# Expert tiles begun from six routed batches and interleaved with the last two attention batches

**Trace summary.** The page is one execution under the profiler, slowest core; times in us unless marked ns, Lnnn a source line. Parts: engine busy times, 40 slices in busy tenths (PEclk is TensorE's granted clock), DMA queues, the critical chain, the costliest instruction groups (busy, mean ns, idle before and its releaser), DMA issues.

```text
span 697.6 us, 10415 instructions
## 1 busy us (share of the span) xinstructions
PE 524.6 (75%) x3562; PEld 423.7 (61%) x3562; DVE 414.6 (59%) x1005; ACT 278.3 (40%) x586; POOL 272.7 (39%) x384
## 2 busy tenths in 40 slices
PE   3276878888888988887652579999067898988866
PEld 2153545656565756564542479899056787877766
DVE  2443556757675766564424367976156787876642
ACT  2404454555546463615200247555022334333322
POOL 3606160736364545403022433432477544533200
PEclk9656989999999999989976699999679999999998
DMA  7500000010101010101000374444611011100000
GB/s 293 232 0 17 2 16 16 27 37 17 47 1 48 1 47 2 46 1 47 15 16 16 119 262 106 107 111 104 205 38 54 9 38 46 47 15 16 1 16 30
DMA packets 31347, 39.56 MB, mean 57 GB/s; under 512 B 9632, under 2 KB 27552, under 8 KB 30400
## 3 DMA queue, kind: packets, MB, share of 16 engines
q1 hardware_dynamic: 26016, 25.31, 10.9%
q0 software_dynamic: 4432, 9.33, 5.3%
q10 hardware_dynamic: 848, 4.26, 1.6%
HBM read 27.25 MB, written 11.51 MB: 56 GB/s over the span
## 4 chain that ended last, share of the span: by engine, by line
PE 54%; DVE 20%; ACT 11%; DMA 6%; issue 4%; POOL 3%; ACTq 2%; SPq 0%; DVEq 0%; POOLq 0%
PE bank_c L1301 5%; PE bank_s L1201 4%; ACT pT L705 3%; DVE nmx L909 3%; PE bank_p L1201 3%; PE bank_s L1332 3%; PE bank_g L1205 3%; PE bank_c L1205 3%; PE bank_c L1283 3%; PE bank_g L1207 2%; PE bank_c L1206 2%; PE bank_g L1206 2%; PE bank_c L1207 2%; DMA tb_x<-row_ids 2%; PE bank_p L1569 2%
## 5 line engine op out<-in xcount | busy, mean ns | idle before, releaser
L705 ACT ACTIVATE pT<-bank_s 128x512 f32<-128x512 f32 x128 | 69.5, 595 | 39.7 <-PE bank_s L1332 39.3
L909 DVE TENSOR_REDUCE nmx<-bank_c 128x2 f32<-128x512 f32 x80 | 55.1, 689 | 40.6 <-PE bank_c L1301 36.3
L568 POOL DMA_INDIRECT xt<-h_rows,tb_x x39 | 38.0, 975 | 64.1 <-DMA tb_x<-row_ids 56.2
L1301 PE MATMUL bank_c<-kT,qT 64*128 64x256 f32 x160 | 42.6, 348 | 25.0 <-DVE nmx L909 20.2
L472 POOL TENSOR_TENSOR rt<-raw,rope_sb 128x384 f32<-128x384 f32 x16 | 16.1, 1004 | 115.0 <-ACT raw L644 101.9
L1301 PEld LDWEIGHTS bank_c<-kT,qT 64*128 64x128 f32 x160 | 25.4, 198 | 49.2 <-DVE nmx L909 37.9
L850 DVE TENSOR_TENSOR mh_lo<-bank_s,mh_hi 128x512 fp32r<-128x512 f32 (+1 forms) x42 | 27.3, 651 | 37.0 <-ACT mh_hi L634 36.8
L1332 PE MATMUL bank_s<-qT,kT 64*128 64x512 f32 x128 | 36.9, 514 | 10.1 <-ACT pT L705 6.0
L577 POOL DMA_INDIRECT yg<-y_rows,row x32 | 31.5, 983 | 22.0 <-DMA y_rows<-yt 13.4
L1580 PE MATMUL bank_c<-w3q,fT_hi 128*128 128x256 f32 x96 | 27.3, 316 | 13.2 <-DVE fT_lo L850 13.2
L1283 PE MATMUL bank_c<-pT,vv 128*32 128x256 f32 x512 | 35.1, 393 | 1.3 <-ACT pT L705 1.2
(11 more groups left out here) (278 smaller groups left out, 1763.7 us busy)
## 6 DMA issues: line engine op xcount, KB each, us to landing
y_rows<-yt SPq DMA_DIRECT2D x39, 128.0 KB, 2.3
we_raw<-in_w_e SPq DMA_DIRECT2D x4, 1216.0 KB, 13.8
xL<-in_x SPq DMA_DIRECT2D x8, 256.0 KB, 3.0
xW<-in_x SPq DMA_DIRECT2D x8, 256.0 KB, 2.8
h_rows<-hB SPq DMA_DIRECT2D x8, 256.0 KB
x_mid<-xW SPq DMA_DIRECT2D x8, 256.0 KB, 2.2
xB<-x_mid SPq DMA_DIRECT2D x8, 256.0 KB, 4.2
out_y<-xB SPq DMA_DIRECT2D x8, 256.0 KB, 2.1
```

The costliest lines, as they stand in the source:

```text
L568: ops.indirect_dma_start(xt[i % 4][:, :], None, h_d[:, :], bass.IndirectOffsetOnAxis(ap=tb_x[:, i:i + 1], axis=0)).then_inc(m_in[i % 4], 16)
L705: ops.activation(probs(a, h, tc), bS[h], ACT.Exp).then_inc(a_exp, 1)
L909: ops.tensor_reduce(dst, first_bank(u).rearrange("p (st n) -> p st n", st=NT), AX.X, ALU.max, negate=True).then_inc(a_max, 1)
L1301: ins = nc.tensor.matmul(first_bank(u)[:, st * S:(st + 1) * S], qT[r, q0:q0 + P], kT[r, a * S:(a + 1) * S], start=True, stop=True)
```

**Starting point.**

- time, median of 3 runs: 705.36 us (703.39 to 705.97)
- span of the profiled execution, first to last instruction: 697.6 us
- median time less that span: 7.8 us
- PE busy: 524.6 us, 75% of the span
- DVE busy: 414.6 us, 59%
- ACT busy: 278.3 us, 40%
- POOL busy: 272.7 us, 39%

**Reference program.**

```python
x = x + attention0(layernorm(x))               # 16 heads, 8 kv heads, head size 16, rope, softmax
x = x + moe(layernorm(x))                      # below
x = x + attention1(layernorm(x))               # linear, per batch
x = x + ternary_mlp(layernorm(x))              # weights quantised to -1, 0, 1

def moe(X):                                    # X: 2048 rows of 256
    scores = sigmoid(X @ gate_w.T)             # 8 experts
    idx = top_2(scores + router_bias)
    w = scores[idx] / sum(scores[idx])
    y[e] = (silu(X @ W1[e]) * (X @ W3[e])) @ W2[e]        # 176 wide, for the two chosen experts
    shared = (silu(X @ sw1.T) * (X @ sw3.T)) @ sw2.T      # 352 wide, for all rows
    return sum_k(w[k] * y[idx[k]]) + shared
```

**Patch.** Three things are changed together.

1. The table is built three times (`table(0)`, `(1)`, `(2)`): from six, seven and eight routed batches. The first two hand out only tiles that are full by then for certain: 17 after six batches, 21 after seven (`full_tiles`), counted from the lowest possible number of full tiles. `taken` keeps how many tiles of each expert are handed out. Each table has its own offset between list and tile, so the rows at which results are found (`row`) take three offsets and two comparisons, with five products on POOL in place of one on DVE.
2. The last three steps of phase A are one string, `DRAIN`, in which S(6) (u) stands beside the end of A(7), and 14 slots of the tiles (M) among W(7) and S(7). X, Y, Z are the tables; G is where POOL fetches the first three tiles' rows and where PE waits for the expert weights. SP's order is written out to match: the row numbers of tiles 0 to 16 are loaded behind `h_rows` of batch 6, those of 17 to 20 behind `h_rows` of batch 7, the rest from tile 12 on.
3. What the tiles need moves out of the way of attention's buffers: the two PSUM banks `bank_c` and `bank_p` trade their parts in the tiles, buffers are laid out anew, and the loads of layer 1 are split. ACT issues `wb_raw`, `t12` and `rope1` (2.69 MB) behind the last piece of A(7) and `br_f` and `t3` (1.34 MB) in the first piece of `prep`, which is now in slot 17. Pieces of `prep` change places, and the splits of `wb_lo` go from DVE to POOL.

Rows of batches 6 and 7 in `h_rows` are first set to zero by one transfer at the start (512 KB), from a buffer that POOL now clears whole.

```diff
+TABLE_FROM = (0, full_tiles(6), full_tiles(7), NTILE)
+IDS_AT, AHEAD = 12, 3
+DRAIN = "AsAtAtAsAtsAssAsAwAsAwXAwAuAuAuAu" + "GTuTuTuYWMWMMWMSMSMSSMSMSZSMMMMMM"
...
         def phase_a(*streams):
+            *streams, table, ready, tiles = streams
...
-            for step in range(-1, BATCHES + 3):
+            last = BATCHES - 1
+            for step in range(-1, BATCHES):
...
+            drain = {"A": stream["A"](last), "t": stream["T"](last - 1), "T": stream["T"](last), "w": stream["W"](last - 1), "W": stream["W"](last),
+                     "s": stream["S"](last - 2), "u": stream["S"](last - 1), "S": stream["S"](last),
+                     "X": table(0), "Y": table(1), "Z": table(2), "G": ready(), "M": tiles}
+            for c in DRAIN:
+                next(drain[c])
...
+            mid_out(BATCHES - 3)
+            rows_out(BATCHES - 2)
+            table_ids(0, *TABLE_FROM[0:2])
+            mid_out(BATCHES - 2)
+            rows_out(BATCHES - 1)
+            table_ids(1, *TABLE_FROM[1:3])
             for i in range(NTILE):
-                if i + 8 < NTILE:
-                    load_ids(i + 8)
...
+                if i == 9:
+                    mid_out(BATCHES - 1)
+                if i == IDS_AT:
+                    table_ids(2, TABLE_FROM[2], TABLE_FROM[2] + 8)
+                if i >= IDS_AT and TABLE_FROM[2] + 8 + i - IDS_AT < NTILE:
+                    load_ids(TABLE_FROM[2] + 8 + i - IDS_AT)
+                rows_back(i)
...
-            ops.memset(pT[0][:, 0:ROWS // P], 0.0).then_inc(setup, 1)
+            ops.memset(pT[0][:, :], 0.0).then_inc(setup, 1)
...
+            def ready():
+                pool.wait_ge(a_qkv, at(BATCHES, NT, 0))
+                for i in range(AHEAD):
+                    fetch(i)
+                yield
...
+                for i in range(4):
+                    c = slice(i * 512, (i + 1) * 512)
+                    pool.wait_ge(q_hi, i + 1)
+                    ops.tensor_tensor(wb_lo[:, c], wb_raw[:, c], wb_hi[:, c].bitcast(F32), ALU.subtract).then_inc(q_lo, 1)
+                    yield
...
                 take(bC[0], uo[:, 512:1024], a_pv, at(b, 4, 4), a_u)
+                if b == BATCHES - 1:
+                    act.dma_start(wb_raw[:, :], w_b).then_inc(c_in["b1"], 16)
+                    act.dma_start(t12[:, :], tern12).then_inc(c_in["b2"], 16)
+                    act.dma_start(cs1[:, :], rope1).then_inc(c_in["b4"], 16)
...
+            def table(k):
+                a, n = TABLE_FROM[k], TABLE_FROM[k + 1] - TABLE_FROM[k]
...
+                link(ops.tensor_tensor(left, ntl, taken, ALU.subtract))
...
+                if k < 2:
+                    link(ops.tensor_scalar(st, st, -1.0, float(n), ALU.mult, ALU.add))
+                    link(ops.scalar_tensor_tensor(out=st, in0=st, scalar=0.0, in1=left, op0=ALU.max, op1=ALU.min))
+                    link(ops.tensor_tensor(taken, taken, st, ALU.add))
```

276 lines of the change are left out of this document (166 added, 110 removed).

**Predicted.** PE was taken as the bound in the tiles, but not in the 45.3 us from W(7) to the first expert product, which tiles would fill. -35.6 + 9.1 + 6 - 5.9 + 1 = -25.4 from 705.4 gave 680 us, range 669 to 692.

**After the run.** New time over old: 0.9758, so faster.

The changed kernel takes 687.86 us (median of 4 runs, 685.99 to 690.45) against 704.38 us for the kernel before (median of 4): a ratio of 0.9758, 95% interval 0.9728 to 0.9787, so 15 to 19 us less. I had said 680 us, in a range of 669 to 692. The direction, the range and most terms hold; the gain is 16.5 us where I had 25.4.

What follows compares the result with a forecast made beforehand.

Steps and rivals of the forecast that it cites:

- First expert product: From W(7) to the tiles: comes at 356.3 instead of 391.95, -35.6 us, bounds -42.4 and some -29.
- the first table: On DVE between batch 6's hB and bhT_lo: some 4.7 us, mostly hidden, bhT_lo ending at 330.7 instead of 330.0.
- S(6) inside A(7): On PE ahead of A(7)'s last scores: delays them, so W(7) starts at about 349.5, 3 us later than before.
- Among the tiles: First expert product to last tile matmul: moved work +9.1, third table +6, prep's hole -5.9, t3 +1 us.
- Moved work and third table: In the tiles: W(7)'s rest and S(7) add 9.1 us; third table's pause and low clock together add 6.
- prep: Among the tiles: the hole and its low clock go, -5.9 us; DVE's wait for t3 adds 1, between 0 and 5.
- POOL's splits: wb_lo's splits on POOL in prep: exceed a tile by perhaps 0.2 us in four slots, behind three tiles of lead; 0.
- Behind the tiles and at the start: Phase B unchanged, 207.7 us to the end; larger clearing and 512 KB of zeros at the start cost 0, at most 1.
- The collision: Rival, first tiles: ACT's 2.69 MB collides with row-number loads and gathers, first tiles wait 8 us more; 692 us, chance 0.14.
- Interleaving bound by waits: Rival, 14 slots among W(7) and S(7): a wait of about 2 us in each slot; 708 us, chance 0.05.
- the late start: Rival: tile 0's rows come late, tiles start no earlier than S(7) ends; about 694 us, chance 0.04.
- the tables are covered: Rival: DVE's tables cost PE little and S(6) is no hindrance, first expert product at 350; 670 us, chance 0.15.

Runs made afterwards that it cites:

- s6out: Against the changed kernel, S(6) taken out of A(7) and put behind its last piece, among T(7), as before; 687.03 us, ratio 0.9722 to the kernel before.
- split_scat: As split, and POOL issues batch 7's four scatters two and two, a tile's gather between them; 684.82 us, ratio 0.9662 to the kernel before.
- split: Against the changed kernel, each table cut into three pieces with other work between them; 689.64 us, ratio 0.9688 to the kernel before.
- noint: Against the changed kernel, no tile among W(7) and S(7), all 14 slots behind them and the third table; 703.54 us, ratio 0.9940 to the kernel before.
- ids2: Against the changed kernel, from tile 9 two row-number loads behind each tile's results, not eight in a row ahead; 687.21 us, ratio 0.9695 to the kernel before.

**Why the prediction was right in sign and 8 us too low.**

Working by the cut table, with the mean of two profiles on each side:

**First expert product, -35.6 forecast, -33.6 measured** (81.8 to 48.1 us from A(7)'s second half). The second table is right: 6.39 us from W(7) to the first expert product for 6.8 forecast, and the table itself took 4.0 (355.82 to 359.8). W(7) comes 5.8 us later than before, for 3 forecast. Half of that, 2.9, lies ahead of batch 6's hB, where I had said that nothing changes. W(6)'s products, in the kernel before and then in the changed one:

```profile
319.83:322.60 2.77, 2.77 (x30) 2.08 (x30) 0.94 (x2) 0.88 (x3) 0.00 (x0) 1.00 0.28 95
324.27:327.00 2.73, 2.73 (x12) 2.60 (x12) 0.00 (x0) 0.56 (x2) 0.00 (x0) 0.50 0.28 96
```

W(6) ran at a granted clock of 0.50 there in both profiles of the changed kernel and in six of the experiments', at 1.00 in both of before's and in four of the experiments'; up to that place the order of the work is the same in all the changed ones, so with that order it comes and goes with the execution. Whether the change makes it more frequent (8 of 12 profiles, against none of two) is not shown. The other 2.9, from hB to W(7), is the size I gave, but not in the parts I gave, so in that the figure is luck. S(6) does hold up the last scores: A(7)'s last copy ended 16.5 us behind hB, for 14.9 forecast and 8.4 before. But most of that comes back behind it. I put 1 us on the first table and 2 on S(6) inside A(7); S(6)'s place is worth 0.9 (s6out), and with the first table cut the way from hB to W(7) is 2.1 and 3.1 us shorter (split_scat, split). The changed kernel's DVE, in order of time, shows the table holding up the split: bhT_lo began at 335.50 without a pause ahead of it:

```profile
330.21 0.73 DVE L954 TENSOR_SCALAR hB<-xW,ffn_mv,ffn_rs 128x256 f32<-128x256 f32 x2 [1.18 <-POOL ffn_rs L522]
...
335.50 0.69 DVE L940 TENSOR_TENSOR bhT_lo<-bank_g,bhT_hi 128x512 fp32r<-128x512 f32 x1
```

Its ACT had bhT_hi ready at 334.35:

```profile
333.75 0.60 ACT L719 ACTIVATE bhT_hi<-bank_g 128x512 fp32r<-128x512 f32 x1 [0.45 <-PE bank_g L1309]
```

That is 1.15 us; before, it was DVE that waited 3.96 us for bhT_hi. What makes the remainder of the 2 to 3 us I have not isolated.

**Among the tiles, +10.2 forecast, +17.8 measured** (98.1 to 115.9). This is the error. The whole stretch as a window, before and after:

```profile
391.95:489.63 97.68, 90.81 (x623) 85.39 (x622) 69.24 (x159) 55.25 (x132) 34.16 (x35) 0.97 0.50 142
362.35:477.86 115.51, 102.06 (x678) 96.81 (x679) 80.35 (x203) 56.98 (x138) 49.07 (x53) 0.93 0.40 103
```

In the mean of two profiles each PE has 10.8 us more of matmuls and 7.0 us more of idle time; the forecast, parted in the same way, had 9.3 (9.1 + 2 - 1.8) and 0.9 (4 + 1 - 4.1). So some 6 of the 7.6 us that were missing are waits, and 1.5 matmuls. Moved work and third table, +15.1 together, come near: noint, where both lie ahead of the first expert product, has a stretch that is 13.9 us shorter, with 2.78 us of wait for a tile's rows in it that are 0.77 in the changed kernel. The third table's pause was 3.29 us for 3.5 to 4. The parts of the matmul time agree less well: "15.03 us at 0.72" takes for the matmuls' clock the mean of a window in which PE also pauses at 1.00. Counted product by product (a row block's 12, for one, take 3.93 us at half clock, so 1.97 at full), I estimate some 9 us at full clock in place of 10.8, so about 7.5 in place of 9.1, and the lower granted clock among the tiles (0.93 and 0.95 in two profiles, against 0.97 in both of before's) made up for it. The step that failed is prep: "-5.9" for the hole that goes and "+1, between 0 and 5" for t3, with 0 for POOL's splits. The hole went, but five pauses of 8.4 us came. I had read that a load of 128 row numbers took 8.46 us under a bulk load, and used it only for the first tiles. I had not followed SP's queue: in the new order eight such loads stand ahead of tile 12's results, and the next that waits is ACT, for a result buffer, and behind it PE. ids2 takes 5.1 us off the stretch, the later sums over t3 0.5, and the splits on DVE 2.1: 7.7 us, as much as the shortfall of this term. The first of these is clear of the 0.8 us by which two profiles differ; how the other 2.6 divide between t3 and the splits is not settled, since the granted clock moved by 1.2 us between them.

The 0 for POOL's splits should have been 0.9 (waits alone) to 2.1 us. I had argued that a tile's steps on DVE read PSUM and are not lengthened, and they were not; but the steps on the row numbers, which stand between two tile steps, read two inputs from SBUF. The Trainium skill ("GPSIMD Engine Reference", Key points) names contention with DVE instructions of two SBUF inputs, and says that elementwise work is about twice as fast on DVE; here the trace agrees with both, 1.94 us for 0.19 and 1.28 for 0.68. Applied in the prediction, for 3 us, it would have been nearer than my 0 if all of the 2.1 us is put down to the splits, and no nearer if only the 0.9 is.

**Behind the tiles and at the start, 0 forecast:** 208.8 and 209.5 us against 208.0 and 210.8, and no lag at the start that before's second profile doesn't have.

**The base.** I took the 7.8 us between the median and the profiled span for time outside the span, as the text ahead of the prediction also says. Only 1.8 are; the other 6 are the quick execution that the profile had caught. The sum was a difference and was put on the median, so the 680 is not moved by it, but a reader who compares the two first profiles finds a gain of 10.9 us and is misled.

**The rivals.** The collision came true in kind, at other tiles than I had named: 687.86 lies between the likeliest 680 and its 692. Interleaving bound by waits is refuted by noint: the 14 slots among W(7) and S(7) save 13.5 us. The first expert product refutes the late start, and the pauses of 3.55 and 3.29 us that the tables are covered. Of the signs, the first expert product came at 362.35 for 356 and the last tile matmul at 477.86 for 465; the granted clock through the interleaved slots was 0.91 and not 0.5, and PE waited for xt only 0.60 and 0.77 us (0.57 and 1.54 in the second profile).
